# Repeat 0 selects one of each octet's eight tiles on TensorE, repeat 1 two as before; signs and counts in another order

**Profile.** How to read it: one execution, slowest core, us unless ns; L and a number is a source line. 1 busy time by engine, 2 the same in 40 slices (tenths; PEclk the granted TensorE clock), 3 DMA queues, 4 the chain that set the end, 5 groups by cost and what they waited for, 6 DMA issues and landing times.

```text
span 7745.6 us, 166222 instructions
## 1 busy us (share of the span) xinstructions
PE 5717.6 (74%) x46247; PEld 3719.4 (48%) x46247; DVE 3740.8 (48%) x10287; ACT 3259.5 (42%) x7565; POOL 5621.4 (73%) x5778
## 2 busy tenths in 40 slices
PE   2566666666666666666665469999999999999975
PEld 1444444444444444444444245555555555555555
DVE  2444444444444444444444435555555555555533
ACT  0455555555555555455553423333333333333321
POOL 5777777777777777777773777777777777777760
PEclk9666565666665666666666668988889888899875
DMA  5222222222222222222221212222222222222221
GB/s 57 32 38 38 38 36 38 38 38 36 38 37 39 36 37 38 37 37 38 37 38 29 45 34 43 44 43 42 45 42 44 43 43 42 43 42 45 42 53 41
DMA packets 1078668, 310.94 MB, mean 40 GB/s; under 512 B 821596, under 2 KB 1076180, under 8 KB 1076689
## 3 DMA queue, kind: packets, MB, share of 16 engines
q1 hardware_dynamic: 893991, 252.31, 16.5%
q0 software_dynamic: 183744, 47.27, 8.5%
HBM read 193.74 MB, written 105.78 MB: 39 GB/s over the span
## 4 chain that ended last, share of the span: by engine, by line
POOL 48%; PE 22%; issue 18%; DVE 6%; DMA 2%; SPq 1%; DVEq 1%; ACT 0%; POOLq 0%; ACTq 0%
POOL xg L881 48%; PE bank L990 5%; PE bank L1056 5%; PE bank L1081 3%; PE bank L1039 2%; DVE arena L1688 2%; DVE hot_phi L1626 2%; PE bank L1095 1%; PE bank L1197 1%; PE bank L1035 1%; DVE fresh L1641 1%; PE bank L1066 1%; DMA xg<-in_x,src_c 1%; DMA arena<-agg 0%; DMA hist<-zeros 0%
## 5 line engine op out<-in xcount | busy, mean ns | idle before, releaser
L881 POOL DMA_INDIRECT xg<-in_x,src_c x3224 | 3085.6, 957 | 1001.3 <-issue 974.0
L881 POOL DMA_INDIRECT xg<-hx_tab,src_c x2488 | 2495.6, 1003 | 830.4 <-issue 752.7
L1056 PE MATMUL bank<-arena 128*128 128x512 bf16 x7176 | 1771.7, 407 | 2.0 <-DVE arena L1726 1.3
L1248 ACT ACTIVATE arena<-steps_no,bias_c 128x401 bf16<-128x401 f32 x3224 | 1716.3, 620 | 16.2 <-DMA hx_tab<-arena 15.7
L1035 PE MATMUL bank<-slot_hot,xg 128*32 128x8 f32 x12896 | 296.4, 196 | 1769.9 <-DVE arena L1688 1769.1
L1035 PEld LDWEIGHTS bank<-slot_hot,xg 128*32 128x32 f32 x12896 | 234.8, 134 | 2141.9 <-issue 2134.4
L990 PE MATMUL bank<-arena,hot_phi 128*125 128x401 bf16 x3224 | 1242.8, 538 | 9.1 <-ACT arena L1248 6.9
L1688 DVE TENSOR_TENSOR arena<-bank,xg 128x1024 f32<-128x1024 f32 x806 | 981.0, 1217 | 536.4 <-DMA xg<-hx_tab,src_c 364.4
L1056 PEld LDWEIGHTS bank<-arena 128*128 128x128 bf16 x7176 | 731.3, 106 | 931.9 <-issue 264.1
L1307 ACT COPY x_sb<-bank 128x16 f32<-128x16 f32 x806 | 136.4, 169 | 2266.8 <-PE bank L1039 2265.2
L1640 DVE TENSOR_TENSOR h_most<-h_most,hwin 125x400 bf16<-125x400 bf16 x403 | 148.7, 369 | 1857.9 <-PE bank L990 1857.9
(11 more groups left out here) (201 smaller groups left out, 4375.1 us busy)
## 6 DMA issues: line engine op xcount, KB each, us to landing
xg<-in_x,src_c POOLq DMA_INDIRECT x3224
h_tab<-h_sb SPq DMA_DIRECT2D x403, 128.0 KB
h_sb<-h_tab SPq DMA_DIRECT2D x403, 128.0 KB
arena<-in_src SPq DMA_DIRECT2D x184, 256.0 KB
xg<-hx_tab,src_c POOLq DMA_INDIRECT x2488
hist<-hwin SPq DMA_DIRECT2D x403, 97.7 KB
ef_sb<-in_edge_attr SPq DMA_DIRECT2D x100, 208.0 KB
arena<-hist SPq DMA_DIRECT2D x4, 2539.1 KB
```

Of the source, the lines that this page charges most:

```text
L881: pool.indirect_dma_start(out=xg[:, o % RING, k, 0:NC], out_offset=None, in_=rows_of, in_offset=bass.IndirectOffsetOnAxis(ap=src_c[:, par, ...
L1056: mm = pe.matmul(bank[2 + par][:, 0:GE], xt[:, k, g, :], node_hot[:, g, :], start=(g == 0 and k == 0), stop=(g == XG - 1 and k == PARTS - 1))
L1248: act.activation(signs[:, o % 2, k, 0:NV + 1], steps_no[:, :], ACT.Sign, bias=bias_c[:, par, OT * o + k:OT * o + k + 1]).then_inc(act_sign ...
```

**Starting point.**

| what | value |
|---|---|
| time, median of 3 (lowest to highest) | 7753.62 us (7746.34 to 7756.6) |
| profiled execution: its own time, its span | 7747.38 us, 7745.6 us |
| granted TensorE clock, mean of the profiled execution | 0.726 of full speed |
| busy share: PE, DVE, ACT, POOL | 74%, 48%, 42%, 73% |
| fetches from `x` (repeat 0), from `hx_tab` (repeat 1) | 3224, 2488 |
| repeat 0, 2000 to 3000 us: PE, DVE, ACT, POOL busy | 662.75, 483.10, 521.97, 758.58 us |
| repeat 1, 5500 to 6500 us: PE, DVE, ACT, POOL busy | 940.38, 547.10, 370.34, 767.47 us |

**Task.**

```
w = relu(edgefeats @ fnet_w1 + fnet_b1) @ fnet_w2 + fnet_b2      # one 16x16 matrix per edge
for _ in range(2):                                               # NREPEATS
    xj = hx[edge_src]                                            # the row of each edge's source
    m = einsum('ei,eio->eo', xj, w.reshape(-1, 16, 16))
    agg = segment_sum(m, edge_dst) * inv_deg
    hx = gru_cell(agg, hx, ...)
x = layernorm(x + hx)
out = segment_sum(take(take(x, dst), dst), src)                  # the second layer
x = layernorm(x + out)
```

**Change tried.** In repeat 0, in the same 23 blocks, the last tile of each octet is no longer fetched but selected on TensorE: 13 groups of nodes times 3 parts for each pair of octets, each product 256 columns wide (repeat 1 keeps two tiles and 512 columns). The sums of repeat 0 take bank 5, so both parities of the counts now use bank 4. `x` is loaded and split for this in block 1 of repeat 0. ScalarE's order in an octet becomes signs, then placed rows and copies (it was copies, then signs). VectorE adds the counts of an octet to the window one octet later, after that octet's `spread_rows`.

```diff
-TP = 2
-GE = 2 * TP * P
+TPS = (1, 2)
+GES = [2 * tp * P for tp in TPS]
...
-            if r == 0 or (isinstance(b, int) and not B0 <= b + (o + ahead) // OPB <= B1):
+            if isinstance(b, int) and not B0 <= b + (o + ahead) // OPB <= B1:
                 return None
-            return (b + (o + ahead) // OPB - B0) * BG + (o + ahead) % OPB // 2
+            return (b + (o + ahead) // OPB - B0) * BG + (o + ahead) % OPB // 2 + r * NGROUPS
+
+        def half_of(r, b, o, ahead):
+
+            return (b + (o + ahead) // OPB - B0) * (BG // 2) + (o + ahead) % OPB // 4 + r * (NGROUPS // 2)
 
         def by_hand(r, b):
 
-            return OT - TP if r == 1 and not (isinstance(b, int) and not B0 <= b <= B1) else OT
+            return OT if isinstance(b, int) and not B0 <= b <= B1 else OT - TPS[r]
 
         def rows_in(r, b, o):
 
-            u, few = b * 2 + o // RING + 1, 16 * (OT - TP)
-            before = 128 * r * NSLOT[o % RING]
-            if r == 0 or (isinstance(b, int) and b < B0):
-                return before + 128 * u
-            if isinstance(b, int) and b > B1:
-                return before + 128 * 2 * B0 + few * 2 * (B1 - B0 + 1) + 128 * (u - 2 * (B1 + 1))
-            return before + 128 * 2 * B0 + few * (u - 2 * B0)
+            def up_to(r, u, known):
+
+                few, first, last = 16 * (OT - TPS[r]), 2 * B0, 2 * (B1 + 1)
+                if not known:
+                    return 128 * first + few * (u - first)
+                return 128 * min(u, first) + few * max(0, min(u, last) - first) + 128 * max(0, u - last)
...
+        def rows_bank(r, par):
+
+            return bank[2 + par] if r == 1 else bank[5]
+
+        def hot_cols(r, par):
+
+            return slice(0, GES[1]) if r == 1 else slice(GES[0] * par, GES[0] * (par + 1))
...
+            def src_load(r, b, o, ahead):
+
+                n, par = group_of(r, b, o, ahead), (o + ahead) // 2 % 2
+                if n is None:
+                    return
+                octet = (b + (o + ahead) // OPB) * OPB + (o + ahead) % OPB
                 hold(sp, bits_cut, n + 1)
-                sp.dma_start(src_all[:, o // 2 % 2 ^ 1, :].rearrange("p (a e) -> p a e", a=2),
-                             src_spread(first)).then_inc(src_all_in[o // 2 % 2 ^ 1], 16)
-
-            def src_spread(first):
-
-                two = src[bass.ds(first * P, 2 * TE)].rearrange("(a e) -> a e", a=2)[:, 0:TP * P]
-                return two.unsqueeze(0).to_broadcast([P, 2, TP * P])
+                two = src[bass.ds((octet * OT + OT - TPS[r]) * P, 2 * TE)].rearrange("(a e) -> a e", a=2)
+                sp.dma_start(src_all[:, par, 0:GES[r]].rearrange("p (a e) -> p a e", a=2),
+                             two[:, 0:TPS[r] * P].unsqueeze(0).to_broadcast([P, 2, TPS[r] * P])
+                             ).then_inc(src_all_in[par], 16)
...
-                        n = group_of(r, b, o, 10)
-                        if n is not None and o % 2 == 0:
-                            src_load(b, o, n)
+                        if o % 2 == 0:
+                            src_load(r, b, o, 6 if r == 0 else 10)
+                        if r == 0 and isinstance(b, int) and (b, o) == (1, 0):
+                            hold(sp, xt_zero, 1)
+                            rows_load(x)
...
             def count_octet(q, o):
 
                 hold(pe, phi_hot, q + 1)
-                hold(pe, hwin_out, q + 1)
+                hold(pe, hwin_out, q + 2)
                 for k in range(OT):
                     hold(pe, act_signed, OT * q + k + 1)
-                    mm = pe.matmul(bank[4 + o % 2][0:NP_, 0:NV + 1], hot_phi[:, o % 2, k, 0:NP_],
+                    mm = pe.matmul(bank[4][0:NP_, 0:NV + 1], hot_phi[:, o % 2, k, 0:NP_],
                                    signs[:, o % 2, k, 0:NV + 1], start=(k == 0), stop=(k == OT - 1))
...
+                    for part in parts:
+                        hold(pe, node_hot_done, DHOT * n + DHOTS[part])
+                        hold(pe, act_hot_done, AH * 2 * n + AH * (part + 1))
+                        if part == 0:
+                            hold(pe, rows_placed, n + (1 if r == 1 else 2))
+                            if first_group(n, r):
+                                hold(pe, xt_split, PARTS * (r + 1))
+                        for g in range(HALF) if part == 0 else range(HALF, XG):
+                            for k in range(PARTS):
+                                mm = pe.matmul(rows_bank(r, par)[:, 0:GES[r]], xt[:, k, g, :],
+                                               node_hot[:, g, hot_cols(r, par)],
+                                               start=(g == 0 and k == 0), stop=(g == XG - 1 and k == PARTS - 1))
+                            mm.then_inc(node_hot_used, 1)
...
                         edge_sums(b, o, par)
-                        if o % 2 == 0:
-                            row_sums(group_of(r, b, o, 6), (o + 6) // 2 % 2, 0)
-                        else:
+                        if r == 1 and o % 2 == 0:
+                            row_sums(group_of(r, b, o, 6), (o + 6) // 2 % 2, (0,))
+                        if r == 1 and o % 2 == 1:
                             row_folds(group_of(r, b, o, 3), (o + 3) // 2 % 2)
-                            row_sums(group_of(r, b, o, 5), (o + 5) // 2 % 2, 1)
+                            row_sums(group_of(r, b, o, 5), (o + 5) // 2 % 2, (1,))
                         if o == 6 and not (known and b >= HB - 1):
                             turn_edges(r, b + 1, 1 - par)
                         if r == 0 and o == 13:
                             turn_keys(b, par)
                         if counts(r, b) and (r == 0 or o < octets_in(counted_block(r, b))):
                             count_octet(counted_block(r, b) * OPB + o, o)
+                        if r == 0 and o % 2 == 1:
+                            row_sums(group_of(r, b, o, 3), (o + 3) // 2 % 2, (0, 1))
                         w = window_before(b, o)
                         wpar = (o // WO + 1) % 2
                         if w is not None and o % WO == 1:
                             window_sums(w, wpar, b * OPB + o // WO * WO)
                         if w is not None and o % WO == 3:
                             window_merge(w, wpar)
+                        if r == 0 and o % 2 == 0:
+                            row_folds(group_of(r, b, o, 2), (o + 2) // 2 % 2)
...
+                def place_rows(b, o, ahead):
+
+                    n, par = group_of(r, b, o, ahead), (o + ahead) // 2 % 2
                     if n is None:
                         return
-                    t0 = b * OPB + o + 3
                     hold(act, rows_folded, n + 2)
-                    hold(act, octet_summed, HOCT + t0 + 2)
-                    slot = (o + 3) % RING
-                    act.copy(xg[:, slot:slot + 2, OT - TP:, 0:NC],
-                             bank[2 + par][:, 0:2 * TP * NC].rearrange("p (a k f) -> p a k f", a=2, f=NC)
+                    hold(act, octet_summed, r * HOCT + b * OPB + o + ahead + 2)
+                    slot = (o + ahead) % RING
+                    act.copy(xg[:, slot:slot + 2, OT - TPS[r]:, 0:NC],
+                             rows_bank(r, par)[:, 0:2 * TPS[r] * NC].rearrange("p (a k f) -> p a k f", a=2, f=NC)
                              ).then_inc(rows_placed, 1)
...
+                def act_hots(b, o, ahead, parts):
+
+                    n, par = group_of(r, b, o, ahead), (o + ahead) // 2 % 2
                     if n is None:
                         return
                     hold(act, bits_cut, n + 3)
-                    hold(act, node_hot_used, XG * n + (HALF if part == 0 else XG))
-                    if not (isinstance(n, int) and n == 0 and part == 0):
-                        hold(act, act_hot_done, 2 * AH * n + AH * part)
-                    for k in range(AH):
-                        g = (HALF if part == 0 else XG) - AH + k
-                        act.activation(apart[:, k, :], low_bits[:, :], ACT.Abs, bias=away_no[:, g:g + 1]
-                                       ).then_inc(hot_apart, 1)
-                    for k in range(AH):
-                        g = (HALF if part == 0 else XG) - AH + k
-                        hold(act, hot_apart, 2 * AH * n + AH * part + k + 1)
-                        act.activation(node_hot[:, g, :], apart[:, k, :], ACT.Relu, bias=1.0, scale=-1.0
-                                       ).then_inc(act_hot_done, 1)
+                    for part in parts:
+                        if r == 1:
+                            hold(act, node_hot_used, XG * n + (HALF if part == 0 else XG))
+                        elif not first_group(n, 0):
+                            hold(act, node_hot_used, XG * n)
+                        if not (first_group(n, 0) and part == 0):
+                            hold(act, act_hot_done, 2 * AH * n + AH * part)
+                        gs = range(HALF - AH, HALF) if part == 0 else range(XG - AH, XG)
```

(125 more changed lines are left out.)

26 lines of the change are left out of this document (13 added, 13 removed).

**Forecast.** GpSimd's fetches were taken to pace repeat 0, with PE and ScalarE fitting beside them and repeat 1 unchanged. At 9.1 us an octet, 368 x 1.0 = about 370 us less gave 7385 us, range 7290 to 7530 us.

**Outcome.** New time over old: 0.9677, so faster.

| what | before | after |
|---|---|---|
| time, median | 7754.37 us | 7502.84 us (7497.61 to 7507.67) |
| ratio, 95% interval | | 0.9677 (0.9661 to 0.9694) |
| span of the profiled execution | 7745.6 us | 7505.9 us |
| mean granted clock | 0.726 | 0.826 |
| fetches from `x` | 3224 | 2856 |

The change makes the kernel 252 us faster, two thirds of the 370 us that were forecast. The first two fences are the kernel after, in the stretches and groups that answer to the earlier trace rows (repeat 0), the third answers to the earlier trace rows (repeat 1). The columns are as before.

A forecast was written before the change was run, and what follows sets the result against it.

The forecast's parts named there:

- GpSimd sets the pace before: Repeat 0 before the change: GpSimd issues a fetch every 1.26 us, so an octet of eight takes 10.1 us.
- A fetch may get dearer, up to 1.31 us: Repeat 0: fetch pitch could rise to repeat 1's 1.31 us, making an octet 9.2 us and the saving 341 us.
- PE fits: 7.1 us an octet at clock 0.89: Repeat 0, TensorE: 4.7 us of old work plus 2.4 us of added products an octet; 10.1 us at clock 0.62.
- A fuller PE is granted a higher clock: Repeat 0, TensorE: more work was expected to raise its granted clock from 0.62, as in repeat 1; 0.89 was used.
- The orders let the engines wait less, and the ring evens out the odd octets: Repeat 0: earlier signs and later counts reduce waits between engines; a ring of eight octets smooths odd octets; no separate size given.
- the strongest way to a slower end: Repeat 0: waits keep PE at clock 0.62, pacing some 11 us an octet, 330 us more, about 8085 us; slower 0.05.
- 368 x 1.0 us: Repeat 0: 368 octets each save 1.0 us by falling to 9.1 us, about 370 us less in all.
- the dearest fetch that was worked out: Repeat 0: a fetch pitch of 1.31 us, as in repeat 1, leaves a saving of 368 x 0.93 = 341 us.

**Why the gain came, and why it was smaller than forecast.**

**The cause.** The time fell by 252 us because 368 of 3224 fetches of repeat 0 are gone, and GpSimd, which issued one every 1.26 us without a break, paced that repeat. It fell by no more because TensorE, with its waits for VectorE and ScalarE, took over the pace (8.2 us busy and 1.3 us idle an octet). The 352 octets between two starts in the trace took 10.17 us each before and 9.51 us after; at seven fetches GpSimd alone allows 8.99 us. Two runs show this. With a further fetch left out of each selected octet the kernel took 7483.1 us, only 20 us less, and GpSimd waited 549 us for TensorE in 2700. With two of the three product parts left out (13 products for a pair of octets in place of 39) it took 7335.4 us, 167 us less, at 8.99 us an octet, and GpSimd waited for TensorE only 2 us in 2700.

**GpSimd sets the pace before: right.** Its idle time before was issue alone (641.9 of 647 us in the stretch from 1000 to 3700 us), and the new orders without the selection gained nothing (7775.1 us, 23 us more than before).

**A fetch may get dearer, up to 1.31 us: too cautious.** The pitch rose from 1.262 us to 1.273 us in the run with a third of the products, where GpSimd paces again. Yet the octet came out at 9.51 us, beyond even the 9.2 us that this dearer fetch would have made. A bound for one engine is no bound for the loop.

**PE fits: 7.1 us an octet at clock 0.89: the step that failed.** The forecast scaled PE's old work by the clock from 6.7 to 4.7 us an octet, added 2.4 us of products, put PE's waits at nothing, and so left the pace to GpSimd at 9.1 us. Measured were 2327.2 us busy in 2700, with 285 octets, so 8.2 us an octet. These are PE's rows for the counts and the window sums before, then for the products, the counts and the window sums after, 1000 to 3700 us:

```profile
L990 PE MATMUL bank<-arena,hot_phi 128*125 128x401 bf16 x2120 | 821.5, 539 | 5.4 <-ACT arena L1248 3.9
...
L1081 PE MATMUL bank<-w2x,arena 128*128 128x64 f32 x1056 | 235.7, 404 | 0.0
```

```profile
L1078 PE MATMUL bank<-arena 128*128 128x256 bf16 x5544 | 725.8, 297 | 14.5 <-issue 13.8
L1012 PE MATMUL bank<-arena,hot_phi 128*125 128x401 bf16 x2272 | 703.2, 423 | 140.9 <-ACT arena L1275 124.0 <-DVE hwin L1684 11.7 <-issue 1.0
L1104 PE MATMUL bank<-w2x,arena 128*128 128x64 f32 x1120 | 250.3, 399 | 0.0
```

The added products were sized well (725.8/285 = 2.5 us). The rest wasn't: without products and folds PE was busy 5.5 us an octet and not 4.7, and the folds, small products that gather the selected rows out of the sums masked by VectorE, were in no term (0.2 us). The clock came to 0.83 and not 0.89, and one mean clock doesn't scale all of the work. The counts went from 539 to 423 ns, as the mean clock while they ran went from 0.53 to 0.82. The window sums only went from 404 to 399 ns: their long bursts already had 0.71 before and had 0.77 after, and between the two levels they gain little (before the change 421 ns in records wholly at 1.2 GHz and 381 ns at 2.4 GHz, where the counts had 552 and 338 ns). On top, PE stood idle 1.3 us an octet, mostly waiting for signs, the mask and other work of VectorE and ScalarE. 8.2 + 1.3 = 9.5 us is the octet. VectorE's added work, from 4.9 to 6.7 us busy an octet, was in no term either. With a third of the products PE was busy 6.9 us an octet, which with 1.3 us of waits stays below GpSimd's 8.99 us. A run that takes away PE's waits alone wasn't made, so how much shorter waits would give by themselves is open.

**A fuller PE is granted a higher clock: right in direction.** The stretch from 1000 to 3700 us, before and then after (length, busy us of PE, PEld, DVE, ACT and POOL, granted clock, DMA share, GB/s):

```profile
1000.00:3700.00 2700.00, 1792.63 (x13585) 1226.90 (x13584) 1298.90 (x4234) 1397.87 (x3246) 2048.04 (x2140) 0.62 0.29 37
```

```profile
1000.00:3700.00 2700.00, 2327.24 (x20634) 1710.41 (x20633) 1912.58 (x6226) 1900.96 (x4761) 1942.74 (x2017) 0.83 0.33 47
```

PE busy went from 0.66 to 0.86 of the stretch and the clock from 0.62 to 0.83, between its two levels of 1.2 and 2.4 GHz. The Trainium skill, "TensorE: Matmul & The Clock Gate", Part 1, says that the default state is throttled and that activity releases the throttle; these rows agree. The busy share alone doesn't give the clock, though: with ScalarE's order put back, 0.89 busy went with 0.67.

**The orders let the engines wait less, and the ring evens out the odd octets: right, and the orders' part far larger than it was told.** Octets at different places of a block took from 4.7 to 14.2 us on average after the change; but with one more fetch left out, where GpSimd is far ahead, the mean only fell from 9.51 to 9.45 us, so missing rows cost the loop no more than 0.06 us an octet. With the selection kept and both orders put back the kernel took 9102.8 us, 1350 us slower than before the change. With ScalarE's alone put back it took 8334.0 us, with VectorE's alone 8570.0 us. So the strongest way to a slower end, waits that keep TensorE at a low clock and make some 11 us an octet, was a real one. It gave 13.85 us an octet at clock 0.67 in the run with both orders back (PE busy 9.5 us of them), and each of the two moves is needed to be rid of it. The Trainium skill, "Trainium Architecture — The Big Picture", "What this means for kernel authors", says that the engines are independent processors, and that work on one does not block another unless a semaphore stands between them. The traces agree: TensorE's idle time before the folds, 583 us of 2700 with both orders back and 129 us after the change, ends with VectorE's mask, for which they wait by a semaphore. What decided here is what stands behind such a wait: each engine works its own list in order, so a wait holds up all that follows it, too. In the old lists the copy of the hidden values stood ahead of the signs on ScalarE, and the counts ahead of the spread rows on VectorE.

**The sum.** Forecast were 368 x 1.0 us. Measured were 352 x 0.66 = 233 us, 32 us in blocks 24 and 25, the last for which fetches are left out and the one behind it, less 5 us up to the end of block 1, 17 us in repeat 1 and 3 us behind it. These make the 240 us between the two profiled executions; between the medians it is 252 us. The 7502.84 us lie in the range of 7290 to 7530 us, near its upper end. That they do is owed to the width of the range: the dearest fetch that was worked out, 368 x 0.93 = 341 us less, ends at about 7412 us, and between that and the slower end of about 8085 us no case was.

**What to carry to other kernels.**

When work is moved off the engine that sets the pace, size the new loop as well: all of the receiving engine's work at the clock that it will have, plus its waits for the others, against the shortened list of the old one. Ask for each wait what else stands behind it in that engine's list, as an order that cost nothing while the old engine was slow (the kernel before was 23 us faster with the old orders) can cost 1600 us when it no longer is. A short test with the moved work cut to a third, and one with still less on the old engine, tell quickly which of the two paces.

**What the runs showed of the hardware.**

A high busy share of TensorE is not the same as a high clock. With ScalarE's order put back, 1000 to 3700 us:

```profile
1000.00:3700.00 2700.00, 2405.20 (x16687) 1507.94 (x16686) 1518.25 (x5005) 1515.99 (x3849) 1573.30 (x1619) 0.67 0.27 38
```

PE counts as busy for 0.89 of the stretch, more than the 0.86 of the kernel after, but was granted 0.67 for 0.83. A product at the lower level lasts longer and so fills more of the stretch. In records wholly at one level the counts took 566 ns at 1.2 GHz and 355 ns at 2.4 GHz in this run, 551 and 351 ns in the kernel after; but 1449 of 1836 ran at the lower level in this run and 735 of 2272 after, which makes the means of 522 and 423 ns. Why the clock stays low at such a busy share wasn't tried.

The fetches of repeat 1 took 1016 ns each after the change and 1007 before in the same stretch, though nothing was changed in what they fetch. That repeat took 3259.9 us for 3243.2. It took 3238.1 us with the orders alone, and 3257 us in the runs with a third of the products and with one more fetch left out, and 3254 us with the selection and both old orders, so it goes with the selection's code and not with the orders. Over the whole repeat a fetch took 1010 ns for 1003, and 2488 x 7 ns = 17 us is all of the difference. Why a fetch takes longer stays open.
